# Counts of twelve rows to a PSUM bank, in three bursts per tile, in a one-hot recommender kernel

**Trace summary.** One profiled execution on the slowest core, in us unless ns is written; L12 is line 12 of the kernel. 1 busy time (PEld: TensorE's weight loads), 2 busy tenths in 40 slices (PEclk: granted clock), 3 DMA queues, 4 the chain that ended last, 5 costly groups with the idle time before them and its releaser, 6 DMA issues.

```text
span 148.2 us, 3356 instructions
## 1 busy us (share of the span) xinstructions
PE 139.2 (94%) x1484; PEld 108.0 (73%) x1484; DVE 115.0 (78%) x93; ACT 67.8 (46%) x118; POOL 0.9 (1%) x7
## 2 busy tenths in 40 slices
PE   5999959898999899999999999999999999999991
PEld 5955638787877588878886888687868786888841
DVE  2999699999999999949995999599959994210032
ACT  4259999545236153526252615361545243431010
POOL 2000000000000000000000000000000000000000
PEclk9999999999999999999999999999999999999999
DMA  3999990000000020002000200020002000200004
GB/s 71 324 321 331 348 358 37 4 0 0 4 0 0 0 93 2 4 0 91 0 0 0 91 0 4 0 86 0 4 0 91 0 0 4 86 0 4 0 0 173
DMA packets 7352, 9.39 MB, mean 63 GB/s; under 512 B 638, under 2 KB 5958, under 8 KB 7338
## 3 DMA queue, kind: packets, MB, share of 16 engines
q1 hardware_dynamic: 7338, 9.18, 18.9%
HBM read 6.61 MB, written 2.56 MB: 62 GB/s over the span
## 4 chain that ended last, share of the span: by engine, by line
PE 68%; DVE 11%; ACT 9%; DMA 5%; issue 4%; SPq 1%; DVEq 0%
PE acc L393 40%; PE counts L374 13%; PE fin L425 9%; DVE hot L200 6%; DMA w_place<-w 5%; DVE w_parts L211 4%; ACT bits L308 4%; PE acc L409 3%; ACT w_parts L294 3%; ACT w_parts L299 2%; PE counts L425 1%; PE acc L420 1%; PE acc L404 1%; SPq L142 1%; DVE y L283 0%
## 5 line engine op out<-in xcount | busy, mean ns | idle before, releaser
L200 DVE TENSOR_TENSOR hot<-lows,digit 100x8192 bf16<-100x8192 bf16 (+1 forms) x18 | 71.0, 3946 | 1.6 <-ACT highs L290 1.5
L393 PE MATMUL acc<-w_parts,bits 128*128 128x512 f32 x280 | 70.5, 399 | 0.0
L308 ACT ACTIVATE bits<-counts 128x640 fp32r<-128x640 f32 x64 | 41.9, 707 | 54.2 <-PE counts L374 53.9
L393 PEld LDWEIGHTS acc<-w_parts,bits 128*128 128x128 f32 x280 | 50.7, 188 | 9.6
L374 PEld LDWEIGHTS counts<-hot 100*128 100x128 bf16 x1024 | 29.0, 96 | 10.5 <-issue 7.6
L374 PE MATMUL counts<-hot 100*128 100x40 bf16 x1024 | 31.9, 180 | 2.5 <-ACT bits L308 1.4
L200 DVE TENSOR_TENSOR hot<-highs,digit 100x2560 bf16<-100x2560 bf16 (+1 forms) x18 | 24.1, 1337 | 0.0
L425 PE MATMUL fin<-w_s,hT 128*128 128x512 f32 (+1 forms) x56 | 16.3, 431 | 0.0
L227 DVE TENSOR_TENSOR y<-fin,b_s 128x625 f32<-128x625 f32 x7 | 5.7, 810 | 11.6 <-PE fin L425 11.6
L425 PEld LDWEIGHTS fin<-w_s,hT 128*128 128x128 f32 x56 | 9.3, 190 | 6.4 <-issue 5.8
L220 DVE TENSOR_TENSOR h<-acc,h_high 128x256 f32<-128x256 f32 x8 | 3.4, 421 | 13.1 <-ACT h_high L317 13.1
(11 more groups left out here) (31 smaller groups left out, 45.7 us busy)
## 6 DMA issues: line engine op xcount, KB each, us to landing
w_place<-w SPq DMA_DIRECT2D x10, 512.0 KB, 9.4
out<-y SPq DMA_DIRECT2D x7, 312.5 KB, 2.5
w_s<-w SPq DMA_DIRECT2D x1, 625.0 KB, 7.6
b_s<-b SPq DMA_DIRECT2D x1, 312.5 KB, 7.8
ids_i<-ids SPq DMA_DIRECT2D x1, 300.0 KB
out<-y SPq DMA_DIRECT2D x1, 256.0 KB, 2.0
ids_i<-ids SPq DMA_DIRECT2D x2, 50.0 KB
out<-y SPq DMA_DIRECT2D x1, 56.5 KB, 1.9
```

The lines of the kernel that those rows point to most:

```text
L200: last = nc.vector.tensor_tensor(hot[:, lo:hi, at:at + width].rearrange("m b (v w) -> m b v w", w=2), digits[:, rows, :].unsqueeze(2).broa ...
L308: nc.scalar.activation(rows.rearrange("p k (x b) -> p k x b", x=2), counts[:, step % COUNT_SLOTS, :, 0:ROWS_PER_BANK * HI] .rearrange("p x ...
L393: last = nc.tensor.matmul(acc[:, half * BANK:(half + 1) * BANK], bits[:, half, k, :], w_parts[:, k].rearrange("p x d -> p (x d)"), start=( ...
```

**Starting point.**

| what | value |
|---|---|
| median of 3 runs (lowest, highest) | 149.47 us (149.21, 149.9) |
| the profiled execution, its span | 150.01 us, 148.2 us |
| PE busy | 139.2 us (94%) |
| DVE busy | 115.0 us (78%) |
| ACT busy | 67.8 us (46%) |
| counts to bits, 128x640, mean (L308) | 707 ns |
| counting matmuls (L374) waited for bits / for one-hot rows | 1.4 us / 1.0 us |

**Reference program.**

```python
B, M, N, D, C = (1024, 100, 5000, 256, 625)
bipr = jnp.zeros((b, n + 1), jnp.float32)
bipr = bipr.at[jnp.arange(b)[:, None], x].set(1.0)   # 100 ids a row, a repeated id counts once
bipr = bipr[:, :-1]
h = bipr @ W1.T + b1          # W1 is 256 x 5000
return h @ W2.T + b2          # W2 is 625 x 256
```

**Patch.** A step of counts is now twelve rows in one bank (480 columns) with four slots, instead of sixteen rows in two banks with two slots. A tile has 11 steps, counted in bursts of 4, 4 and 3 steps, and the one-hot blocks are of 48, 48 and 32 rows. The transposes stand ahead of the first burst, the second layer behind the second. For the first two tiles the lists of all three engines are ordered anew.

```diff
-COUNT_ROWS = 16
-COUNT_SLOTS = 2
-COUNT_STEPS = TILE // COUNT_ROWS
-FIRST_BLOCKS = [(0, 32), (32, 64), (64, 96), (96, 128)]
-BLOCKS = [(0, 64), (64, 128)]
+COUNT_SLOTS = 4
+STEPS = [(lo, min(lo + 12, TILE)) for lo in range(0, TILE, 12)]
+COUNT_STEPS = len(STEPS)
+BURSTS = [(0, 4), (4, 8), (8, 11)]
+FIRST_BLOCKS = [(0, 36), (36, 72), (72, 96), (96, 128)]
+BLOCKS = [(0, 48), (48, 96), (96, 128)]
...
-HI_BEFORE = [11, 20, 28, 34]
+FIRST_HI_BEFORE = [14, 23, 33]
+HI_BEFORE = [11, 21, 31]
...
+        def steps_until(t, row):
+            return t * COUNT_STEPS + 1 + [lo <= row < hi for lo, hi in STEPS].index(True)
...
             one_hot(1, 0)
             split_low(4)
+            one_hot(1, 1)
             dve.wait_ge(ids_landed[2], 16)
...
-            one_hot(1, 1)
             split_low(5)
+            one_hot(1, 2)
             split_low(6)
...
                 add_halves(t)
+                if t + 3 < TILES:
+                    for part in range(4):
+                        cut(t + 3, part)
                 if t + 2 < TILES:
-                    if t + 3 < TILES:
-                        cut(t + 3, 2)
-                        cut(t + 3, 3)
                     one_hot(t + 2, 1)
+                    one_hot(t + 2, 2)
                     finish(t)
...
             split_high(0)
             split_high(1)
             take_low(0)
-            to_bits(0, 0)
+            for step in range(0, 3):
+                to_bits(0, step)
             split_high(2)
-            to_bits(0, 1)
+            take_low(1)
+            widen_tile(1)
+            for step in range(3, 6):
+                to_bits(0, step)
             split_high(3)
-            take_low(1)
-            to_bits(0, 2)
-            to_bits(0, 3)
+            take_low(2)
+            for step in range(6, 8):
+                to_bits(0, step)
+            take_low(3)
+            for step in range(8, 11):
+                to_bits(0, step)
             split_high(4)
-            take_low(2)
-            widen_tile(1)
-            to_bits(0, 4)
-            to_bits(0, 5)
-            take_low(3)
-            to_bits(0, 6)
-            to_bits(0, 7)
...
             subtract_high(0)
-            count(0, 0)
-            count(0, 1)
             subtract_high(1)
-            count(0, 2)
-            count(0, 3)
+            for step in range(0, 3):
+                count(0, step)
             subtract_high(2)
-            count(0, 4)
-            count(0, 5)
+            for step in range(3, 6):
+                count(0, step)
             subtract_high(3)
-            count(0, 6)
-            count(0, 7)
+            for step in range(6, 11):
+                count(0, step)
             pe.wait_ge(bits_ready, COUNT_STEPS)
...
-                for n, before in enumerate(HI_BEFORE):
+                for n, before in enumerate(FIRST_HI_BEFORE if t == 0 else HI_BEFORE):
                     first_layer(t + 1, done, before)
                     done = before
-                    if n == 2:
+                    if n == 0:
+                        transpose_h(t)
+                    for step in range(*BURSTS[n]):
+                        count(t + 2, step)
+                    if n == 1:
                         second_layer(t)
-                    count(t + 2, 2 * n)
-                    count(t + 2, 2 * n + 1)
-                    if n == 1:
-                        transpose_h(t)
                 first_layer(t + 1, done, HI)
```

More of the change, by code:

```diff
@@ L15 @@
 BANKS_OF_CLASSES = ((0, CUT), (CUT, CLASSES))
-COUNT_ROWS = 16
-COUNT_SLOTS = 2
-COUNT_STEPS = TILE // COUNT_ROWS
-ROWS_PER_BANK = COUNT_ROWS // 2
-FIRST_BLOCKS = [(0, 32), (32, 64), (64, 96), (96, 128)]
-BLOCKS = [(0, 64), (64, 128)]
+COUNT_SLOTS = 4
[4 more added lines that the diff above has]
+BLOCKS = [(0, 48), (48, 96), (96, 128)]
 CHUNKS = 10
@@ L31 @@
 DVE_CHUNKS = [4, 5, 6, 7, 8, 9]
-HI_BEFORE = [11, 20, 28, 34]
+FIRST_HI_BEFORE = [14, 23, 33]
+HI_BEFORE = [11, 21, 31]
 WARM_UP = 12
-assert 2 * len(HI_BEFORE) == COUNT_STEPS and TILES % 2 == 0
+assert len(HI_BEFORE) == len(BURSTS) and TILES % 2 == 0
 assert sorted(PE_CHUNKS + DVE_CHUNKS) == list(range(CHUNKS))
-assert CHUNK_HI * CHUNKS == HI and CHUNK_HI * D == 2 * BANK and ROWS_PER_BANK * HI <= BANK
+assert CHUNK_HI * CHUNKS == HI and CHUNK_HI * D == 2 * BANK and 12 * HI <= BANK
 def blocks_of(t):
@@ L83, in recommender @@
         y = sb("y", [TILE, 2, CLASSES], f32)
-        counts = ctx.enter_context(nc.psum_tensor("counts", [P, COUNT_SLOTS, 2, BANK], f32))
+        counts = ctx.enter_context(nc.psum_tensor("counts", [P, COUNT_SLOTS, BANK], f32))
         acc = ctx.enter_context(nc.psum_tensor("acc", [TILE, 2 * BANK], f32))
         fin = ctx.enter_context(nc.psum_tensor("fin", [P, 2 * BANK], f32))
-        fin_last = counts[:, 0].rearrange("p x n -> p (x n)")
+        fin_last = counts[:, 0:2].rearrange("p x n -> p (x n)")
         def diff(c):
@@ L122, in recommender, with slot @@
         pieces = [(0, TILE), (TILE, 2 * TILE), (2 * TILE, BATCH)]
+        def slot(t, step):
+            return (t * COUNT_STEPS + step) % COUNT_SLOTS
+        def steps_until(t, row):
+            return t * COUNT_STEPS + 1 + [lo <= row < hi for lo, hi in STEPS].index(True)
         def rows_of(t):
@@ L195, in one_hot @@
                         dve.wait_ge(digits_ready, t)
-                    dve.wait_ge(counted, (t - 1) * COUNT_STEPS + hi // COUNT_ROWS)
+                    dve.wait_ge(counted, steps_until(t - 1, hi - 1))
                 rows = slice(t * TILE + lo, t * TILE + hi)
@@ L237, in _ @@
             one_hot(0, 0)
-            one_hot(0, 1)
             dve.wait_ge(ids_landed[1], 16)
             cut(1, 0)
-            one_hot(0, 2)
+            one_hot(0, 1)
             cut(1, 1)
@@ L244, in _ @@
             cut(1, 3)
+            one_hot(0, 2)
             one_hot(0, 3)
@@ L262, in _ @@
                 if t + 2 < TILES:
-                    if t + 3 < TILES:
-                        cut(t + 3, 0)
                     one_hot(t + 2, 0)
-                    if t + 3 < TILES:
-                        cut(t + 3, 1)
                 if t == 0:
@@ L302, in to_bits @@
             def to_bits(t, step):
-                rows = bits[:, t % 2, :, step * COUNT_ROWS:(step + 1) * COUNT_ROWS]
+                lo, hi = STEPS[step]
                 act.wait_ge(counted, t * COUNT_STEPS + step + 1)
@@ L308, in to_bits @@
                 nc.scalar.activation(
-                    rows.rearrange("p k (x b) -> p k x b", x=2),
-                    counts[:, step % COUNT_SLOTS, :, 0:ROWS_PER_BANK * HI]
-                    .rearrange("p x (b k) -> p k x b", k=HI), ACT.Sign).then_inc(bits_ready, 1)
+                    bits[:, t % 2, :, lo:hi],
+                    counts[:, slot(t, step), 0:(hi - lo) * HI].rearrange("p (b k) -> p k b", k=HI),
+                    ACT.Sign).then_inc(bits_ready, 1)
             def take_high(t):
@@ L349, in _ @@
             for step in range(COUNT_STEPS):
-                if step == 4:
+                if step == 6:
                     widen_tile(2)
@@ L355, in _ @@
                 take_high(t)
+                take_hT(t)
                 for step in range(COUNT_STEPS):
@@ L358, in _ @@
                         to_bits(t + 2, step)
[L359 to L362, removed]
+                    if step == BURSTS[1][1] - 1 and t + 3 < TILES:
+                        widen_tile(t + 3)
         @block.tensor
@@ L366, in count @@
             def count(t, step):
-                pe.wait_ge(hot_ready, blocks_until(t, (step + 1) * COUNT_ROWS - 1))
+                lo, hi = STEPS[step]
+                pe.wait_ge(hot_ready, blocks_until(t, hi - 1))
                 if t * COUNT_STEPS + step >= COUNT_SLOTS:
                     pe.wait_ge(bits_ready, t * COUNT_STEPS + step - COUNT_SLOTS + 1)
[L371 to L375, removed]
+                for r in range(lo, hi):
+                    last = nc.tensor.matmul(counts[:, slot(t, step), (r - lo) * HI:(r - lo + 1) * HI],
+                                            hot[:, r, 0:LO], hot[:, r, LO:LO + HI], start=True, stop=True)
                 last.then_inc(counted, 1)
@@ L471, in _ @@
                 first_tile(c)
+            for step in range(0, 4):
+                count(1, step)
             first_tile(7)
-            for step in range(4):
-                count(1, step)
             first_tile(8)
```

**Forecast.** TensorE's own work was taken to bound the steady part, a chain through ScalarE, TensorE and VectorE the start. Tile 1's sums 6.5 us late minus 1 us gave +5.5 us: 154.9 us, range 152.3 to 156.9.

**After the run.** Change in run time: +5.9%.

The changed kernel took 158.3 us, the median of 4 runs (157.47 to 159.22), against 149.44 us before (149.21 to 149.9). The ratio is 1.059, with a 95% interval of 1.051 to 1.067. The direction was forecast, but the time lies above the predicted range of 152.3 to 156.9 us. The profiled execution took 159.02 us with a span of 157.2 us, 9.0 us more than the span before.

What follows compares the result with a forecast made beforehand.

Steps and rivals of the forecast that it cites:

- this chain: First 50 us: ScalarE, TensorE and VectorE wait on each other in turn; counts, three banks to bits, split, then subtraction.
- tile 1's sums come 6.5 us late: Start: the delayed first tile, then cuts and tile 2's second block holding the second burst, make tile 1's sums 6.5 us late.
- the steady tiles gain 1 us: Steady part: each tile loses one of four count bursts, worth 0.1 to 0.2 us; six tiles give about -1 us.
- the subtractions were priced at the full clock: First tile on TensorE: subtracting a chunk takes 2.3 us, read from the trace before (10.10 to 12.39).
- The start of the chain: First tile: the first counts stand behind the second subtraction, which ended at 12.39 us in the trace before.
- 27.2 us as forecast: End of the first tile's chain: the last bits are ready near 27.2 instead of 21.9 us.
- The link: VectorE waits for ScalarE's split of chunk 4, put at 28.3 us; VectorE began there at 24.39 us before.
- 1.5 us of one-hot work: VectorE at the split of chunk 4 has done 48 rows of tile 1 instead of 64, another 1.5 us.
- Its time for the sum, 48 us: VectorE's sum of halves, at 44.00 us before, comes near 48 us, and the transposes wait for it.
- the queue of VectorE behind the sum of halves: VectorE: cuts and the second block of tile 2 (5.2 us) hold the second burst.
- VectorE's work fits into the period: Steady part: VectorE needs some 14.5 us around its loop, below the 15.15 us period, so it should keep up.

**Why the direction was right and the time 3.4 us too low.**

**The main cause.** Most of the loss is made in the first tile, by the order of the lists on ScalarE and TensorE. Before, counts, bits, splits and subtractions were interleaved so finely that TensorE, from the first counts to the last, never waited more than 0.27 us in one piece. The change groups them: three banks of bits stand ahead of the next split, the split ahead of the next subtraction, and that subtraction ahead of the next counts. Giving only these two lists their old order, with the twelve-row banks, bursts and blocks kept, brought 158.3 us down to 151.34 us. Giving only the old kernel the grouped order brought 149.3 us up to 155.69 us. The prediction had this chain, engine by engine, and it is why the forecast of slower held. Of the 8.9 us about 3.5 are the low clock that followed the chain's waits, about 3.4 the chain itself at the full clock, and 2.05 the new shape, which is paid in the next pass, where TensorE waits for VectorE.

**Where the forecast's sum fell short.** It was two terms: tile 1's sums come 6.5 us late, and the steady tiles gain 1 us. Measured, the copy of tile 1's high half came 9.16 us late, and everything behind it took 92.7 instead of 92.8 us. So the delay of the start was 2.7 us too small and the gain about 0.8 us too large. Several steps stand behind this, and they do not all point the same way.

**The step that failed most: the subtractions were priced at the full clock.** The prediction took 2.3 us for each, from the trace before, where the clock never fell. But the chain that it described leaves TensorE idle for about 2 us three times, and in the profiled execution the granted clock was lower after each such wait: 0.64, 0.69 and 0.79 as means of the stretches behind. The subtractions took 3.87 and 3.95 us, and the first 16 matmuls of the first layer 5.35 instead of 3.92 us. With idle matmuls in the three waits the clock stayed at 1.00 up to the first layer and the time fell to 154.78 us: 3.5 us of the loss are the low clock in the first tile. The prediction derived the idle stretches and did not ask what they would do to the clock. That 154.78 us is close to the forecast of 154.9 us is luck, since the next steps were off too.

**The start of the chain was placed too late.** The prediction began the first counts at 12.39 us, the end of the second subtraction before. They began at 11.20 us, since the counts no longer stand between the two subtractions. With the waits filled and the clock full the first layer began at 25.99 us, and not at 27.2 us as forecast. This miss of 1.2 us hid part of the clock's: the first layer of the changed kernel began at 28.85 us, only 1.65 us behind the forecast.

**The link was named too narrowly.** The prediction let the delay travel through VectorE's wait for the split of chunk 4. That wait was there (6.63 us), but splitting chunk 4 some 6 us earlier left the time at 158.2 us. The late first layer delays the second burst of tile 1, behind it the widening of tile 2's digits on ScalarE, and behind that the first one-hot block of tile 2, which began at 43.65 us with the split late and at 42.89 us with it early. In the changed kernel VectorE was done with what stood ahead of that block 0.99 us before the widened digits came. So two chains of nearly the same length ran side by side, and the prediction followed the one that ended first. It also named 1.5 us of one-hot work as extra. There is none: between the split of chunk 4 and the sum of halves both kernels write 128 rows. Its time for the sum, 48 us, is the end of the split at 28.3 us plus the 19.6 us that this stretch took before, and leaves the 1.5 us out. The sum came at 50.27 us.

**The second burst waits for VectorE.** The prediction said that the queue of VectorE behind the sum of halves (four cuts and a one-hot block) would hold the second burst of tile 2. It did: in the changed kernel that block was done at 56.00 us and the burst began at 56.06 us. With the old order of the first tile and the new shape, 2.05 us of loss remained, and that burst waited 1.52 us for its block, the transposes 1.44 us for the sum. With the cuts moved behind that block the kernel took 150.6 us, 1.15 us over the kernel before. What makes up these 1.15 us is open.

**A second stretch at the low clock cost nothing.** In the changed kernel the nine matmuls ahead of that burst ran at a low clock and took 3.89 us. With chunk 4 split early nine took 2.33 us in the same place, at the full clock, and TensorE then waited 1.49 us for the block. From the sum of halves to the copy of tile 1's high half it was 14.27 us in both. So the stretch near 52 to 56 us only took the place of a wait, where the low clock in the first tile cost 3.5 us.

**The gain in the steady part, forecast as 1 us, was about nothing.** The period of a tile is 15.15 us before and after. A switch of bursts was worth at most the lower end of the 0.1 to 0.2 us that was claimed, and the second burst, which now waits about 0.1 us for its one-hot block, took it back. That VectorE's work fits into the period was right, and not enough: its block stood late in its list. With VectorE's cuts moved out of the way the period was 15.04 us, so a burst less is worth 0.11 us a tile, 0.6 us in six tiles. Counting itself cost the same: 48 rows took 87.14 - 85.90 = 1.24 us from start to start, 25.8 ns a row, and 32 rows before took 88.81 - 87.98 = 0.83 us, 25.9 ns a row. The Trainium skill, in "TensorE: Matmul & The Clock Gate", section "Wait — 56ns, not 53.3ns?", says that the distance between matmuls never falls below about 25 ns however few columns they have; this trace agrees.

**What to carry to other kernels.**

When a change makes lists on two engines coarser, follow the handovers in the first, unfilled pass before the steady state: a loss there is paid once but in full, here 6.4 us, while six steady tiles had 0.6 us to give. Where such a chain leaves TensorE idle, price the work behind the idle stretch at the lower clock too, and widen the range by the difference, here 3.5 us. And before a wait is named as the carrier of a delay, look for a second chain of nearly the same length that ends at the same instruction.

**What the hardware showed that was not expected.**

TensorE's granted clock fell after several waits of 1.4 to 2.2 us. In one case nothing ran on it from 12.3 to 14.2 us, and the next 4.8 us had a mean of 0.64. In the profiled execution of the kernel before, whose longest wait behind its start was 1.45 us, the clock was full in every slice; other executions of it had means from 0.987 to 1.000. The Trainium skill, in "TensorE: Matmul & The Clock Gate", section "What's actually happening", says that the effective clock is either 1.2 or 2.4 GHz. By these two levels of the Trainium skill, as an estimate, a mean of 0.64 is 72% of the stretch at the lower one. The runs agree as far as they can show it: in the old kernel with the grouped first tile sixteen matmuls of the first layer took 6.65 us in a stretch with a mean of 0.55, near the lower level, against 3.92 us at 1.00.

The length of a wait does not settle it alone. A wait of 1.45 us ahead of the first layer left the clock full in the kernel before, while one of 1.46 us at the same place was followed by 0.55 in the old kernel with the grouped first tile, where TensorE had waited 1.93 and 1.80 us before. Of these two the 1.80 us did not lower the clock: the subtraction behind took 22.32 - 20.04 = 2.28 us. And in the changed kernel with chunk 4 split early a wait of 2.18 us ahead of the first layer was followed by sixteen matmuls in 3.92 us, at the full clock. What else counts stays open.

The clock also varied between executions of the same kernel. The changed kernel had a mean of 0.957 in its two executions of 159.02 and 159.22 us, and 0.967 and 0.978 in those of 157.47 and 157.58 us. Filling the waits with work that is thrown away, 27 matmuls, made the kernel 3.5 us faster.
